# Layer 1 of the next chunk in one block of 13 matmul passes instead of in 6 and 7

### What does this kernel compute?

```python
def _cin_forward(inputs, filters):          # inputs (512, 32, 32), filters (1, 1024, 128), (1, 4096, 128)
    x0 = prev = inputs
    outs = []
    for W in filters:
        z = jnp.einsum('bhd,bmd->bhmd', x0, prev)
        b, h, m, d = z.shape
        cur = jax.nn.relu(jnp.einsum('bpd,pn->bnd', z.reshape(b, h * m, d), W[0]))
        prev = cur
        outs.append(cur)
    return jnp.sum(jnp.concatenate(outs, axis=1), axis=-1)
...
h = jnp.concatenate([z, dense_ctx], axis=1)
h = jnp.maximum(h @ W_top1 + b_top1, 0.0)
h = jnp.maximum(h @ W_top2 + b_top2, 0.0)
y = h @ W_top3
```

### Which lines change?

In chunks 1 to 30 all 13 passes of layer 1 of the next chunk are issued after tile 1; none is issued between tile 0 and tile 1. Chunk 0 is as before. Nothing else is altered, on TensorE or another engine.

```diff
@@ -921,11 +921,9 @@
                 more = not (c + 1 >= CHUNKS)
                 first = c == 0
                 layer2(c, 0, p)
-                if more and not first:
-                    layer1(c + 1, 1 - p, range(0, 2))
                 layer2(c, 1, p)
                 if more:
-                    layer1(c + 1, 1 - p, range(0, 2) if first else range(2, GROUPS + 1))
+                    layer1(c + 1, 1 - p, range(0, 2) if first else range(0, GROUPS + 1))
                 layer2(c, 2, p)
                 if first:
                     layer1(c + 1, 1 - p, range(2, GROUPS + 1))
```

### What did one profiled run look like?

One profiled execution on the slowest core, in us unless ns is written; L12 is line 12 of the kernel. 1 busy time (PEld: TensorE's weight loads), 2 busy tenths in 40 slices (PEclk: granted clock), 3 DMA queues, 4 the chain that ended last, 5 costly groups with the idle time before them and its releaser, 6 DMA issues.

```text
span 844.7 us, 14090 instructions
## 1 busy us (share of the span) xinstructions
PE 832.0 (99%) x3595; PEld 671.8 (80%) x3595; DVE 809.3 (96%) x2450; ACT 700.8 (83%) x2264; POOL 685.3 (81%) x675
## 2 busy tenths in 40 slices
PE   8999999999999999999999999999999999999998
PEld 3777887888887888788878888888888888888875
DVE  4888999999999999999999999999999999999993
ACT  3677888898888889888889888888988888898893
POOL 5557888788888788988888889888888898887781
DMA  5788566877767777667786666777766668775430
GB/s 169 188 211 208 111 151 168 187 162 155 162 135 176 164 182 167 129 145 165 167 189 165 135 156 153 170 176 178 170 140 144 158 165 189 172 157 116 97 62 1
DMA packets 57174, 130.79 MB, mean 155 GB/s; under 512 B 10212, under 2 KB 21316, under 8 KB 57093
## 3 DMA queue, kind: packets, MB, share of 16 engines
q0 software_dynamic: 22096, 67.65, 43.1%
q1 hardware_dynamic: 33458, 59.58, 23.5%
q10 hardware_dynamic: 1539, 2.67, 1.0%
HBM read 59.88 MB, written 4.45 MB: 76 GB/s over the span
## 4 chain that ended last, share of the span: by engine, by line
PE 82%; DVE 10%; DMA 3%; POOL 2%; issue 2%; ACT 1%; SPq 0%; DVEq 0%; ACTq 0%; POOLq 0%
PE t_act L890 12%; PE t_act L891 12%; PE t_act L892 12%; PE t_dve L890 12%; PE t_dve L892 12%; PE t_dve L891 12%; DVE prod L654 5%; PE acc L858 3%; PE acc L860 3%; PE acc L859 3%; DVE z_lo L602 2%; DMA prod<-prod 1%; POOL prod L335 1%; DVE prod L650 1%; PE acc L866 1%
## 5 line engine op out<-in xcount | busy, mean ns | idle before, releaser
L467 ACT ACTIVATE prod<-t_act,weigh 128x128 f32<-128x128 f32 x2048 | 572.0, 394 | 73.4 <-PE t_act L892 67.8
L654 DVE SCALAR_TENSOR_TENSOR prod<-t_dve,weigh,prod 128x128 f32<-128x128 f32 x1792 | 474.6, 343 | 0.6 <-PE t_dve L892 0.5
L321 POOL TENSOR_TENSOR prod<-prod 128x512 f32<-128x512 f32 x250 | 305.4, 1222 | 40.8 <-DMA prod<-prod 30.1
L890 PE MATMUL t_act<-w_hi,cur_hi 128*128 128x512 f32 x512 | 200.5, 392 | 0.0
L890 PE MATMUL t_dve<-w_hi,cur_hi 128*128 128x512 f32 x512 | 199.6, 390 | 0.4 <-DVE prod L654 0.2
L891 PE MATMUL t_act<-w_lo,cur_hi 128*128 128x512 f32 x512 | 199.4, 389 | 0.0
L892 PE MATMUL t_act<-w_hi,cur_lo 128*128 128x512 f32 x512 | 199.4, 389 | 0.0
L892 PE MATMUL t_dve<-w_hi,cur_lo 128*128 128x512 f32 x512 | 199.2, 389 | 0.0
L891 PE MATMUL t_dve<-w_lo,cur_hi 128*128 128x512 f32 x512 | 199.2, 389 | 0.0
L286 POOL DMA_INDIRECT emb<-table_dram,all_ids x128 | 137.2, 1072 | 40.3 <-issue 30.5
L305 POOL DMA_DIRECT2D prod<-prod x125 | 117.9, 943 | 49.9 <-ACT prod L467 23.0
(11 more groups left out here) (103 smaller groups left out, 680.5 us busy)
## 6 DMA issues: line engine op xcount, KB each, us to landing
prod<-prod POOLq DMA_DIRECT2D x125, 512.0 KB, 5.8
x_shift<-x_rows SPq DMA_DIRECT2D x62, 512.0 KB, 6.5
x_pair<-x_rows SPq DMA_DIRECT2D x94, 128.0 KB, 5.4
x_same<-x_rows SPq DMA_DIRECT2D x31, 256.0 KB, 3.2
x_rows<-emb SPq DMA_DIRECT2D x64, 64.0 KB
w_raw<-w_dram ACTq DMA_DIRECT2D x8, 256.0 KB, 4.3
emb<-table_dram,all_ids POOLq DMA_INDIRECT x128, 2.8
w_raw<-wt_dram SPq DMA_DIRECT2D x2, 512.0 KB, 8.4
```

The lines of the kernel that those rows point to most:

```text
L321: nc.gpsimd.tensor_tensor(src[:, dst, :], src[:, dst, :], src[:, other, :], ALU.add).then_inc(folded, 1)
L467: last = nc.scalar.activation(prod[i][:, HEADS * a + j, :], t_act[n % ARING][:, j * MAPS:(j + 1) * MAPS], ACT.Copy, scale=weigh[p][:, i, h ...
L654: nc.vector.scalar_tensor_tensor(dst, src, w, dst, ALU.mult, ALU.add).then_inc(added, 1)
L890: nc.tensor.matmul(bank[:, :], cur_hi[p][:, cols], w_hi[:, w], start=True, stop=False)
```

### How long did it take before?

| | |
|---|---|
| median of 3 runs | 846.92 us (844.98 to 847.52) |
| the profiled execution | 846.49 us, span 844.7 us, granted clock of TensorE 1.00 |
| TensorE matmul (PE) | 832.0 us busy (99%) |
| VectorE (DVE) | 809.3 us busy (96%) |
| ScalarE (ACT) | 700.8 us busy (83%) |
| GpSimd (POOL) | 685.3 us busy (81%) |
| chain that ended last | PE 82%, DVE 10%, DMA 3%, POOL 2%, issue 2% |
| L654 DVE, prod<-t_dve | 474.6 us, 1792 operations |
| L467 ACT, prod<-t_act | 572.0 us, 2048 operations, 73.4 us idle before them |

### Faster or slower?

New time over old: 1.0073, so slower.

The changed kernel takes 850.47 us (median of 21 runs, 846.16 to 857.91), the kernel before 844.88 us on the same chips (median of 21, 840.43 to 850.29). The ratio is 1.0073, 95% interval 1.0054 to 1.0092. The forecast was 853 us.

The account below looks back on a forecast made before the run. TensorE and VectorE were both taken as full, coupled by four VectorE banks. Some 0.25 us lost per chunk over 29 chunks is 7 us, less where VectorE is ahead: 846.9 plus 6 gives 853 us, between 846.5 and 859.

Parts of the forecast that it names:

- TensorE stalls at the first VectorE bank of tile 1, in every chunk: After tile 0, TensorE wants the bank at 408.18, free near 408.9: stall of 0.7 us, 0.9 with the weight load.
- VectorE starves for the last bank of tile 2: At tile 2's last VectorE bank, a 0.9 us stall turns 0.55 us of slack into about 0.35 us of starving.
- Some 0.25 us lost per chunk, 7 us in all, 6 in the forecast: Per chunk: 0.35 us starving, TensorE needing 0.1 us more than VectorE; over 29 chunks 7 us, less where VectorE is ahead.
- TensorE's waits for z_lo give hardly anything back: Four TensorE waits, 1.9 us, could be given back; VectorE has no gap there, so hardly any reaches the end.
- TensorE shifts once and nothing is lost: Stall at tile 1 shifts TensorE once, VectorE keeps 0.5 us slack: 845.5 us; chance of within 0.3% was 0.27.

### Why was the prediction right in its size, and where it missed?

**The main cause.** The block of 13 passes closes a ring of waits: TensorE asks for the first VectorE bank of tile 1 as soon as tile 0 is done, VectorE has only begun tile 0 and frees it late, so tile 1 takes 5.66 us (median of the chunks) instead of 5.44; the 13 passes, ScalarE's relu1 (the ReLU of layer 1) and its first bank of tile 2 come behind it, and VectorE waits for them, 6.2 us in 20 waits. The ring takes 24.96 us a chunk where TensorE's passes alone take 24.73 and VectorE's own work 24.53. 0.23 us by the 28 chunks with such a wait are 6.4 us; the median of the runs moved by 5.6 us, the ratio is 1.0073 (1.0054 to 1.0092). In the one trace of each kernel 29 chunks together differ by only 3.6 us, as chunks were uneven before the change, so that the product comes close to the 5.6 us is in part luck. Runs show the cause: with the block kept and only the order of the banks in tile 1 changed, so that TensorE asks for VectorE's banks later, the ratio was 1.0023 (1.0000 to 1.0046, with 0.5 us of margin under TensorE's 24.73 us, worked out from the starts) and 1.0018 (0.9992 to 1.0044, with 0.75 us). With a smaller shift and 0.1 us of margin it was 1.0051 (1.0029 to 1.0073); that order on the kernel before gave 1.0000, the other two were not run on it.

**"TensorE stalls at the first VectorE bank of tile 1, in every chunk": right.** Its weight load waits 28 times for that engine's banks, 11.8 us in all. The first stall was put at 0.7 to 0.9 us; once the ring runs, tile 1 takes some 0.22 us more than its passes.

**"VectorE starves for the last bank of tile 2": this step missed.** VectorE waited at its first operation of tile 2 instead, for ScalarE. The text had taken ScalarE to be out of it, since it counted only ScalarE's banks of tile 1 and not relu1, which stands ahead of its banks of tile 2. The forecast wait was not far: with the second of ScalarE's two ReLU operations moved behind its first bank of tile 2, the wait for ScalarE vanished and one of 0.24 us for the last bank came, with a median chunk of 24.94 us and 851.44 us for the kernel. The two waits differ by less than 0.1 us, so the size came out well although the wrong one was named; that was luck.

**"Some 0.25 us lost per chunk, 7 us in all, 6 in the forecast": right in size, by two terms that were both too small.** The typical chunk grew by 0.23 us, the kernel by 5.6 us. The 0.25 us were VectorE starving for 0.35 us less the 0.1 us that TensorE's passes take beyond VectorE's work. VectorE's own work is 24.53 us and not 24.6, so the second term is 0.20 us, and VectorE is held for 24.96 less 24.53, 0.43 us. The two errors of some 0.1 us cancel. The 853 us were 2.5 us too high mostly because they started from 846.9 us, the median of three runs, where 21 runs gave 844.9.

**"TensorE's waits for z_lo give hardly anything back": fits.** They were 1.9 us in four waits and are gone, and the kernel is slower. VectorE was idle for only 1.1 us in 700 before the change, so there was little for them to shorten; no run took them away alone.

**"TensorE shifts once and nothing is lost", the strongest way to no loss: fell.** The bank wait returns once a chunk, 28 times, because the delay is handed round: VectorE, held at tile 2 by what comes behind the 13 passes, starts the next tile 0 late by as much and frees its first bank late again.

**Not foreseen: the margin seems to count, not only the typical period.** With two ScalarE banks ahead of the first VectorE bank of tile 1, which leaves 0.1 us of margin, the typical chunk was back at 24.74 us and yet a loss of 0.51% stayed. A likely reason: VectorE has delays of 0.2 to 2 us, when its operations with two SBUF operands meet GpSimd's additions (before the change, each of the 13 chunks longer than 24.8 us holds a drawn-out one), and they are caught up at 0.20 us a chunk only where the ring leaves room; with 0.1 us of margin no chunk was shorter than 24.59 us. The ratios with narrow and wide margin, 1.0051 and 1.0023, have intervals that overlap, so this is not shown. With 3 passes left behind tile 0 and 10 behind tile 1 the ratio was 1.0017 (0.9999 to 1.0036). Whether the last 0.2% of the runs with a wide margin is real stays open: one of the two intervals includes 1 and the other begins at it.

### What carries over to other kernels?

Where two engines are both full, walk the ring of buffers between them once around, over every engine on it, and compare its length with the busiest engine's own work; a pause in the feeding engine may be what makes the ring fit. Count links that are nearly as tight as the one that the trace names, as cutting one alone may give nothing. Leave a ring some tenths of a us under the period if you can, as a delay can only be caught up where there is room. Compare sums over many periods beside medians, and look for small losses on the engine whose operations overlap least and so hide least of a wait, here VectorE, not on TensorE that shows 99% before and after.

### What did the runs show of the hardware?

Two engines draw each other out: with VectorE's product z_last beside GpSimd's addition side<-prod, the one took 1.22 us instead of 0.67 and the other 1.93 us instead of 0.46; a pair of z_lo operations, 1.29 us as a rule, took 3.08 us beside two additions of GpSimd, 2.75 us together instead of 2.11. The Trainium skill, page "SBUF — State Buffer", section "SBUF: two separate sides", says that VectorE operations with two SBUF inputs and GpSimd operations that read SBUF take a shared pair of ports in turn, each for its whole length. The stretched durations on both sides agree with it. Moving one of VectorE's products, 1.14 us of its time, from behind tile 3 to ahead of tile 2, where three such operations then stood in a row beside GpSimd's additions, took the kernel before from 844.65 to 862.45 us, three times the loss of the change under study.
